# New orders of steps on five engines in a fused convolution and mixture-of-experts kernel

### What does this kernel compute?

```python
x_in   = silu(bn1(einsum('bchw,oc->bohw', x, w1)))           # 256 -> 128 channels
tokens = x_in.transpose(0, 2, 3, 1).reshape(-1, 128)          # 204800 tokens
logits = tokens @ router_w.T + router_b                       # 4 experts
topw, topi = top_k(softmax(logits), 2)                        # the best two
wd     = zeros((N, 4)).at[arange(N)[:, None], topi].set(topw / topw.sum(-1, keepdims=True))
ye     = silu(bn_e(einsum('nc,eoc->neo', tokens, ew[:, :, :, 1, 1])))   # all four experts
mix    = einsum('neo,ne->no', ye, wd)
out    = silu(bn3(einsum('bchw,oc->bohw', mix, w3))) + x      # 128 -> 256 channels
```

### What was edited?

Each engine's step has its lines in another order. On TensorE the second half of the output product of a chunk moves into the next step, behind the router, and expert 3 moves behind it. On ScalarE the two output silus stand half a step apart, the experts 0 to 2, the mix and the tanh move into the step before, and on VectorE the products and sums are turned by half a step in the same way. On GpSimd the residual runs for chunk s - 3 in place of s - 4. On SyncE store and load of a piece get places of their own, the load with its own wait for the residual. The broadcast of the second chunk of a pair is issued a chunk later than that of the first, and between the small transfers of a pair and its first broadcast now lie a broadcast of the pair before, and a store and a load where there is one.

```diff
-RESIDUAL_AT = 3.35
-ROWS_AT = 2.2
-ALL_AT = 1.78
+ROWS_AT = 2.0
+ALL_AT = 0.9
+STORE_AT = 4.2
+LOAD_AT = 3.3
...
-            def piece(k):
+            def store_piece(k):
                 sp.wait_ge(res_added, last_chunk(k) + 1)
                 store(k)
+
+            def next_load(k):
                 if k + X_PIECES < n_pieces:
+                    sp.wait_ge(res_added, last_chunk(k) + 1)
                     load(k + X_PIECES)
...
-            by_step = [(last_chunk(k) + RESIDUAL_AT, piece, k) for k in range(n_pieces)]
+            by_step = []
+            for k in range(n_pieces):
+                by_step += [(last_chunk(k) + STORE_AT, store_piece, k), (last_chunk(k) + LOAD_AT, next_load, k)]
             for n in range(0, n_chunks, 2):
                 by_step += [(n - ROWS_AT, gates_to_rows, n), (n - ALL_AT, gates_to_all, n),
-                            (n - ALL_AT, gates_to_all, n + 1)]
+                            (n + 1 - ALL_AT, gates_to_all, n + 1)]
...
             def step(s):                      # GpSimd
-                residual(s - 4)
-                turn_sign(s + 2)
-                weights(s + 2)
                 split_x(s + 7)
+                part_sums(s + 4)
                 half_signs(s + 3)
                 signed_logits(s + 3)
-                part_sums(s + 4)
+                residual(s - 3)
+                turn_sign(s + 3)
                 whole_logits(s + 4)
                 differences(s + 4)
+                weights(s + 3)
...
             def step(s):                      # ScalarE
-                output_silu(s - 2, 0)
                 high_x(s + 8)
-                expert_silu(s, 0)
-                high_mix(s - 1)
-                expert_silu(s, 1)
-                expert_silu(s, 2)
-                gap_tanh(s + 3)
+                token_silu(s + 7)
                 output_silu(s - 2, 1)
-                token_silu(s + 7)
                 expert_silu(s, 3)
                 flips(s + 4)
                 high_tokens(s + 7)
+                expert_silu(s + 1, 0)
+                expert_silu(s + 1, 1)
+                output_silu(s - 1, 0)
+                expert_silu(s + 1, 2)
+                high_mix(s)
+                gap_tanh(s + 4)
...
             def step(s):                      # VectorE
                 if s == LATE_WEIGHTS_AT:
                     late_weights()
+                turn_logits(s + 4)
+                ranks(s + 3)
+                add(s - 1, 2)
+                halves_in(s + 3)
+                mul(s - 1, 3)
+                low_tokens(s + 6)
                 gaps(s + 3)
+                add(s - 1, 3)
+                mul(s, 0)
+                mul(s, 1)
+                low_mix(s - 1)
+                add(s, 1)
                 who_beats(s + 4)
-                mul(s, 0)
-                low_mix(s - 1)
-                mul(s, 1)
+                turn_gates(s + 3)
                 mul(s, 2)
-                ranks(s + 4)
-                add(s, 1)
-                turn_logits(s + 5)
-                mul(s, 3)
-                add(s, 2)
-                turn_gates(s + 3)
-                halves_in(s + 4)
-                add(s, 3)
-                low_tokens(s + 7)
...
             def step(s):                      # TensorE
                 expert(s, 2)
                 conv(s + 7)
+                router(s + 6)
+                output(s - 2, 1)
                 expert(s, 3)
-                router(s + 6)
-                output(s - 1, 0)
                 expert(s + 1, 0)
                 expert(s + 1, 1)
-                output(s - 1, 1)
+                output(s - 1, 0)
```

### What did one profiled run look like?

One profiled execution on the slowest core, in us unless ns is written; L12 is line 12 of the kernel. 1 busy time (PEld: TensorE's weight loads), 2 busy tenths in 40 slices (PEclk: granted clock), 3 DMA queues, 4 the chain that ended last, 5 costly groups with the idle time before them and its releaser, 6 DMA issues.

```text
span 2906.4 us, 44535 instructions
## 1 busy us (share of the span) xinstructions
PE 2556.5 (88%) x11209; PEld 1964.2 (68%) x11209; DVE 2471.2 (85%) x4837; ACT 2475.9 (85%) x4403; POOL 2255.2 (78%) x2211
## 2 busy tenths in 40 slices
PE   5989888888888898889898898888888889889987
PEld 4766666666666666667676676666666667666765
DVE  5988888888888888889888888888888888888888
ACT  4988888888888888889888888888888888888887
POOL 4878778777777788778787787777777777777775
PEclk9999999999999999999999999999999999999999
DMA  6888888888888888888888888888888888888887
GB/s 212 283 296 295 300 298 292 291 291 292 299 294 295 299 296 301 301 295 301 292 298 291 301 291 297 290 293 292 294 298 294 296 295 297 294 296 292 291 295 250
DMA packets 243206, 847.70 MB, mean 292 GB/s; under 512 B 23812, under 2 KB 27400, under 8 KB 191752
## 3 DMA queue, kind: packets, MB, share of 16 engines
q1 hardware_dynamic: 242952, 844.86, 83.1%
HBM read 631.79 MB, written 212.99 MB: 291 GB/s over the span
## 4 chain that ended last, share of the span: by engine, by line
DMA 56%; DVE 20%; issue 9%; SPq 8%; PE 3%; ACT 2%; POOL 1%; DVEq 0%; ACTq 0%; POOLq 0%
DMA gates_dram<-weight_T 28%; DMA x_ring<-in_x_dram 23%; DVE acc L674 6%; DMA out_dram<-out_ring 4%; SPq L313 3%; DVE acc L662 3%; DVE ps_y L662 3%; DVE mix_lo L680 3%; SPq L322 2%; DMA gates<-gates_dram 1%; SPq L291 1%; ACT ps_y L496 1%; PE ps_tok L737 1%; DVE tok_lo L651 1%; DVE turned_logits L601 1%
## 5 line engine op out<-in xcount | busy, mean ns | idle before, releaser
L496 ACT ACTIVATE ps_y<-ps_y,shift 128x512 f32<-128x512 f32 x1600 | 1050.3, 688 | 36.4 <-PE ps_y L737 34.1
L423 POOL TENSOR_TENSOR x_lo<-x_ring,x_hi 128x1024 fp32r<-128x1024 f32 x400 | 961.8, 2404 | 20.1 <-ACT x_hi L459 20.0
L431 POOL TENSOR_TENSOR out_ring<-out_ring,x_ring 128x1024 f32<-128x1024 f32 x400 | 957.7, 2394 | 16.8 <-ACT out_ring L514 16.5
L662 DVE TENSOR_TENSOR ps_y<-ps_y,gates 128x512 f32<-128x512 f32 x1200 | 792.2, 691 | 2.3 <-ACT ps_y L496 2.2
L514 ACT ACTIVATE out_ring<-ps_out,shift 128x512 f32<-128x512 f32 x800 | 579.7, 725 | 221.8 <-DMA out_dram<-out_ring 213.7
L737 PE MATMUL ps_y<-tok_hi,wT_hi 128*128 128x512 f32 x1600 | 650.3, 406 | 126.9 <-DVE mix_lo L680 126.0
L737 PE MATMUL ps_y<-tok_lo,wT_hi 128*128 128x512 f32 x1600 | 630.4, 394 | 0.0
L737 PE MATMUL ps_y<-tok_hi,wT_lo 128*128 128x512 f32 x1600 | 630.3, 394 | 0.0
L662 DVE TENSOR_TENSOR acc<-ps_y,gates 128x512 f32<-128x512 f32 x400 | 274.4, 686 | 377.7 <-ACT ps_y L496 345.6
L674 DVE TENSOR_TENSOR acc<-ps_y,acc 128x512 f32<-128x512 f32 x800 | 543.2, 679 | 0.0
L459 ACT ACTIVATE x_hi<-x_ring 128x1024 fp32r<-128x1024 f32 x400 | 433.1, 1083 | 126.4 <-DMA x_ring<-in_x_dram 126.2
(11 more groups left out here) (64 smaller groups left out, 3882.3 us busy)
## 6 DMA issues: line engine op xcount, KB each, us to landing
gates<-gates_dram SPq DMA_DIRECT2D x400, 1024.0 KB, 6.7
x_ring<-in_x_dram SPq DMA_DIRECT2D x320, 640.0 KB, 11.5
out_dram<-out_ring SPq DMA_DIRECT2D x320, 640.0 KB, 9.8
gates_dram<-weight_T SPq DMA_DIRECT2D x800, 4.0 KB
out_ring<-in_L_conv_ew_dram SPq DMA_DIRECT2D x1, 2304.0 KB, 10.6
w_raw<-in_L_conv_w_dram SPq DMA_DIRECT2D x2, 128.0 KB, 11.0
bn_v<-in_L_conv_bn_v_dram SPq DMA_DIRECT2D x1, 0.5 KB
bn_v<-in_L_conv_ebn_v_dram SPq DMA_DIRECT2D x1, 2.0 KB
```

The source lines that it names most:

```text
L423: nc.gpsimd.tensor_tensor(x_lo[:, n % 2], x_ring[:, :, x_place(n)], x_hi[:, n % 2].bitcast(F32), ALU.subtract).then_inc(x_lo_made, 1)
L431: nc.gpsimd.tensor_tensor(out_ring[:, :, out_place(n)], out_ring[:, :, out_place(n)], x_ring[:, :, x_place(n)], ALU.add).then_inc(res_adde ...
L496: nc.scalar.activation(ps_y[:, e], ps_y[:, e], ACT.Silu, bias=shift[:, 1 + e:2 + e])\
L662: nc.vector.tensor_tensor(where, ps_y[:, e], gates[:, n % GATE_SLOTS, e], ALU.mult)\
```

### How fast was the old version?

| what | value |
|---|---|
| median of 3 runs | 2917.66 us |
| the profiled execution | 2908.07 us, its span 2906.4 us |
| busy TensorE (PE) | 2556.5 us (88%) |
| busy VectorE (DVE) | 2471.2 us (85%) |
| busy ScalarE (ACT) | 2475.9 us (85%) |
| busy GpSimd (POOL) | 2255.2 us (78%) |
| DMA | 847.70 MB, mean 292 GB/s; the main queue's packets take 83.1% of 16 engines' span |
| granted TensorE clock | 0.986 of full speed, mean |
| last chain: DMA gates_dram<-weight_T | 28% of the span |
| last chain: DMA x_ring<-in_x_dram | 23% of the span |
| last chain: DVE | 20% of the span |

### Faster or slower?

Run time went down by 12.5%.

The changed kernel took 2551.18 us, the median of 4 runs (2547.01 to 2565.61), against 2916.98 us before (2916.26 to 2921.77, 4 runs). The ratio is 0.8752, with a 95% interval of 0.8716 to 0.8788: 12.5% faster, 366 us.

A forecast was written before the change was run, and what follows sets the result against it. It took a loop through SyncE's queue as the bound. Of ScalarE's 339.9 us of store and load waits (2568 us left if all went, from 2908.07), about 140 us would stay saved: 2778 us, range 2650 to 2925 us.

The forecast's parts named there:

- That SyncE's queue makes the pace: Middle of the kernel: no engine is full; SyncE waits 1611.6 us for small gate transfers, 8.1 of each pair's 14.5 us.
- How the loop costs time: Small transfer (6.95 us), late store (10.24 us), output silu needing the freed ring place, then TensorE and VectorE to next gates.
- The sum: ScalarE's waits for stores (213.7 us) and loads (126.2 us), 339.9 us together; about 140 us of it stays saved.
- the two fifths: Share of ScalarE's 339.9 us of store and load waits expected to stay saved, about 140 us.
- New waits would take over: ScalarE and VectorE (85% each) and DMA (83.1%) near full, tied by single PSUM banks, so new waits take much back.
- What the moved engine steps bring: Residual comes a chunk earlier for store and load; output products half a step apart spare TensorE standing behind the first silu.
- The way to the slower side: Broadcasts land too late for VectorE's first product: 0.3 us more for each of 400 chunks, about 3040 us; slower chance 0.18.

### Why was the prediction right in direction and wrong in size?

The main cause of the measured outcome is one thing in SyncE's order of transfers. In the kernel before, nothing stood between the small gate transfers and the broadcasts that wait for them, so once in each pair of chunks SyncE stood still (1611.6 us in 200 waits), and the DMA engines ran empty before it went on. With one number of the kernel before changed (the place of store and load, from 3.35 to 4.0), a store and a load stand there in 157 of the 200 pairs; with all engines' orders kept, the time so fell from 2902.01 to 2557.64 us, ratio 0.881 (0.8795 to 0.8824). The whole change has 0.8752 (0.8716 to 0.8788).

**That SyncE's queue makes the pace: right.** The prediction named the loop through SyncE's wait of 1611.6 us for the small transfers. With the four other engines' new orders alone the kernel took 2911.87 us against 2913.23, with SyncE's alone 2655.87 us.

**How the loop costs time: wrong.** The prediction followed the chain of waits: the small transfer, the late store, the output silu that needs the place in the ring. But with the engines' new orders alone ScalarE waited only 50.5 us for stores, against 213.7 before, and the time did not move. The late store was one sign of the loop; the loss that the traces show is that the DMA engines ran dry. Before, their share was 0.00 from 1538.5 to 1540 us, at the end of a wait that ended at 1539.19. From 200 to 2400 us, in stretches of a quarter of a microsecond, it was under 0.25 for 345.8 us before, for 337.0 us with the engines' new orders alone, and for 96.2 us after the change. An estimate from these, scaled to the spans: about 457 us before and 111 us after, 346 us less, where the span lost 359 us. This empty time doesn't rank all runs by itself. The kernel with the one number changed still has 168.0 us of it; with one broadcast between the small transfers and the next broadcasts, and stores and loads moved out, it is 98.8 us, and yet the kernel took 2631.76 us. A hole may cost time only where SyncE, once it is over, is already late, not where SyncE runs ahead and waits for the gates (1198.1 us with the one number changed); that reading fits the waits, but no run tested it. The Trainium skill, page "DMA: Bandwidth & Descriptors", section "Anatomy of one DMA — SWDGE (gpsimd) path", says, in a passage on transfers that GpSimd issues, that DMA engines do not wait on semaphores: the issuing sequencer does, before dispatch, and the engines just consume their queues. The trace agrees for transfers that SyncE issues, with the share of 0.00 while SyncE stood.

**The sum: the step that failed.** The prediction took ScalarE's waits for stores and loads, 339.9 us, as all that there was to win, and let only two fifths of it (about 140 us) stay saved, because new waits would take over the rest; 366 us went. The term that was mis-sized is the two fifths. Of the 339.9 us, 1.5 us are left after the change; ScalarE's other idle time hardly moved (90.6 us before, 98.6 after), and its busy time fell by 28.3 us. The prediction did say that 2568 us would be left if all of ScalarE's waits for DMA went; it then argued itself away from that. But it is in part luck that these waits come so near to what went: with the engines' new orders alone they fell to 51.6 us, and the time stayed, as ScalarE then waited elsewhere (319.9 us for TensorE). An estimate from the trace of before, made afterwards, comes as near by the DMA engines: the span was 2906.4 / 200 = 14.5 us for a pair, in which their share was under 0.25 for 2.3 us on average (345.8 of 2200 us). Without that it is about 12.2 us a pair, some 2450 us in all; VectorE's and ScalarE's busy times, 2471.2 and 2475.9 us, set much the same limit. The changed kernel spans 2547.7 us.

**New waits would take over: wrong.** ScalarE and VectorE at 85% and DMA at 83.1% were called close to full, once those waits were gone, with single PSUM banks between them. This is the reason it gave for the two fifths. They went to 96%, 96% and 92.7% with few new waits: ScalarE's idle time is 100.1 us after, against 430.5 before. An engine's busy share, when a loop outside it sets the pace, says how much slack it has, not that it will stand in the way.

**What the moved engine steps bring: little, by these runs.** The prediction counted on the residual a chunk earlier and on the two output products half a step apart. The engines' new orders are worth nothing without SyncE's, and the one number brought most of the gain with the old ones. They do repair what the change's own SyncE order makes: there the load waits for the residual by itself, ahead of a broadcast in the queue, and with the old engine orders VectorE waited 143.2 us for broadcasts; with all of the change it is 55.8 us, and 2551.18 us in place of 2655.87. (SyncE's own wait for the residual is no measure of it: 761.8 us with the old engine orders, 1074.3 with all of the change.) Which engine's order does that is not settled: with GpSimd's new order added to SyncE's alone the kernel took 2869.4 us, and VectorE in its old order waited 357.4 us for GpSimd.

**The way to the slower side: there, but small.** The prediction feared that broadcasts issued only one chunk before they are needed would land too late, at 0.3 us for each chunk, and put the time 120 us above that of before. VectorE's wait for broadcasts grew from 30.8 to 55.8 us. They do land later after their issue (a median of 8.0 us against 6.7), but so they do with the one number changed (8.0 us), where both broadcasts of a pair are issued together as before. With both issued together, and all else as changed, the kernel took 2520.24 us (ratio 0.8656, 0.8634 to 0.8679), and VectorE waited 20.1 us: by the two ratios, from runs that were not timed beside each other, this part of the change costs about 1%.

### What carries over to other kernels?

When one queue issues a small transfer, waits for it, and issues everything else after, put independent bulk between the two: with nothing there the wait emptied the DMA engines of this kernel in every round from 1400 to 1600 us, while with a store and a load there SyncE could wait 647.3 us for the small transfers in the fastest kernel of all (2520.24 us). What is put there matters too: with a broadcast alone, and half of the stores and loads a chunk later, it was 2631.76 us. Look at the DMA share in short stretches around the end of such a wait; a mean of 83% over the kernel can be full speed with a hole in every round. And when a change has many parts, look for the smallest edit of the kernel before that has the suspected effect: here one number cut the time by 11.9%, the whole change by 12.5%.

### What did the runs show of the hardware?

Transfers of 4 KB took 7 to 11 us from issue to landing in the chains before, about as long as stores of 640 KB (a median of 9.8 us). They stood behind bulk of the same queue; with one store and load moved from ahead of them to behind them, SyncE's wait for them fell from 1611.6 to 475.9 us. The Trainium skill, page "DMA: Bandwidth & Descriptors", section "Queues, rings and completion order", says that each DMA engine consumes the descriptors of a ring in order, though a later one may finish its write first; these durations agree with the order.

The DMA engines can do much more than the mean showed: 296 GB/s from 200 to 2400 us before, 341 GB/s after, and single stretches of 3 us with more than 400:

```profile
1504.00:1507.00 3.00, 3.00 (x15) 2.38 (x14) 3.00 (x8) 3.00 (x6) 2.36 (x4) 1.00 1.07 425
1507.00:1510.00 3.00, 3.00 (x17) 2.55 (x17) 3.00 (x6) 3.00 (x8) 2.92 (x4) 1.00 1.02 412
```

These are stretches of the kernel before with the one number changed; the last two columns are the DMA share and GB/s.

TensorE's clock dipped in the loop, too. Here is the stretch in which TensorE was busy 1.06 us of 3.00, in the kernel before:

```profile
1533.00:1536.00 3.00, 1.06 (x5) 0.58 (x5) 1.49 (x5) 0.77 (x2) 2.68 (x3) 1.00 1.03 406
```

From 1537 to 1539.5 us, when TensorE was busy again, the granted clock was 0.50 of full speed, the lower level of 1.2 GHz; by 1540 us it had risen to 1.00. Over the kernel it was 0.986 before and 0.997 after, about 1% apart. TensorE's busy time fell by more, 4%, from 2556.5 to 2456.2 us; what made up the rest the runs don't show. The clock doesn't set the time here: with the engines' new orders alone it was 0.968, and the time was that of before.
